# Loads of the input and stores of the output issued by ScalarE instead of SyncE in a fused macaron block (FFN, attention, FFN)

## The chip, the cores and the metric

The kernel runs on one core of a Trainium2 chip. The metric is the device time of one execution in microseconds (us), the median over several runs. Engines are named as in the profile: PE is the matmul engine (PEld its weight loads), DVE is VectorE, ACT is ScalarE, POOL is GpSimd, and SP is SyncE, which computes nothing and here only issues DMAs. "SPq" rows are DMA issues in SP's instruction stream. An engine's instruction stream is in order: what stands behind a waiting instruction waits too.

## What is computed

Input x holds 32 sequences of 512 tokens with 256 features, in float32. Cut to what matters:

```
def ffn(x):                                  # x: layer-normed tokens
    gate = fp4_linear(x, w_gate)             # 256 -> 704; both operands quantized to FP4 in blocks of 16
    y    = fp4_linear(x, w_up)
    return fp4_linear(silu(gate) * y, w_down)  # hidden quantized again, 704 -> 256

def attn(x):
    p = softmax((x Wq' + bq)(x Wk' + bk)' / 16)
    p = eye + p - mean(eye + p)
    return p @ x

x = x + 0.5 * ffn(layernorm(x))
x = x + attn(layernorm(x))
x = x + 0.5 * ffn(layernorm(x))
```

## The kernel before

After a preamble that quantizes, dequantizes and transposes the weights (they stay in SBUF), the program is one software pipeline without a hardware loop. `schedule()` cuts time into **slots**: an iteration `it` for each sequence, with eight slots `j` = 0 to 7 each. In one iteration the pipeline works on several sequences at once: the four token tiles of the first FFN of sequence `it` start in slots 0 to 3, the four tiles of the second FFN of sequence `it-2` in slots 4 to 7, the two attention queries (256 tokens each) of sequence `it-1` in slots 0 and 2. "Fronts" (layernorm, quantization and the transposition of a whole sequence ahead of an FFN) start in slots 0 and 4, the attention front in slot 6. Every engine walks over the same list of slots with an `emit(s, pair)` of its own; `s.tile[4]` is the tile that started four slots earlier, so an entry with a larger age is a later step of the same piece of work. Within a slot the order of an engine's instructions is the order of the `if` statements in its `emit`, written out by hand. Engines meet only in semaphores. DVE numbers its ages four lower than the others: its step `tile[3]` runs at the same time as `tile[7]` of ACT, PE and SP.

**SP.** Per sequence it issues, in emit order, transposes by DMA: `hT` (L521, one for each FFN tile: the hidden tile h_dq turned so that PE can contract over it), `pT` (L507, two for each query: the probabilities), `aT` (L497, two), `xT` (L551, one for each front: f_dq turned for the gate and up products). Two plain DMAs of 512 KB stand between them. The **store** (L527, slot 7) writes the finished sequence from x3 (printed as x_later) to HBM; it stands behind the slot's `hT` and ahead of its first `pT`. It waits for `down_added` of the last tile of the second FFN, which DVE's L1134 signals. The **load** (L541, slot 2) brings the next sequence into one of the two buffers x0 (printed as x); it stands behind the slot's second `pT` and ahead of `xT`. It waits for `down_added` of the last tile of the first FFN of the sequence that held the buffer. Who needs them: ACT waits for the load in slot 7 (`x_loaded`), five slots on; DVE waits for the store of a sequence when it writes the same half of x3 two sequences later (`stored`).

**ACT.** Its slot begins with `h_sigma` (L676), then `p16` high part 0 (L683), the row of layernorm, attention and quantization steps, `h_y` (L748), `h_sh` (L750), `silu` (L838), and ends with `f_sh` (L894), the two Exp of a query (L900, L904) and `s_scale` (L929, which waits for DVE's reciprocal L1125). In slot 7 the last step is `s_scale`, in slot 2 it is `f_sh`.

**DVE.** Of its steps these matter here: `hid` (L1118, reads the PSUM of gate and up and waits for silu), `h_am` (L976), `h_t` (L1022, waits for ACT's h_y), the low parts of the probabilities (L996 and L1002, which need ACT's high parts L683 and L742), `s_nmax` (L1014, waits for PE's scores), and the residual addition (L1134, waits for PE's down product and signals `down_added`).

**PE.** L1226 is the helper for gate/up, scores, attention and projections, L1292 the down product.

Of the kernel before, what the change touches and what calls it, by code (L numbers as in the profile page):

```python
# [31 lines left out]
TILES = TOKENS // P  # L32
# [122 lines left out]
def macaron_kernel(nc, x_in, wq_in, bq_in, wk_in, bk_in, wg_in, wu_in, wd_in, out):  # L155
    slots, info = schedule()
# [5 lines left out]
    x_view = x_in.rearrange("s (t p) d -> s p t d", p=P)  # L162
    out_view = out.rearrange("s (t p) d -> s p t d", p=P)

    ctx = ExitStack()
    with ctx:  # L166
# [10 lines left out]
        x0 = sb("x0", [P, 2, TILES, D])  # L177
        x_later = sb("x_later", [P, 3, 2, TILES, D])
        x1, x2, x3 = (x_later[:, i, :, :, :] for i in range(3))
# [118 lines left out]
        x_loaded = [sig(f"x_loaded{i}", 16) for i in range(2)]  # L298
        stored = [sig(f"stored{i}", 16) for i in range(2)]
# [11 lines left out]
        down_added = sig("down_added", TPP)  # L311
# [154 lines left out]
        @block.sync  # L466
        def _(sp):
            wv = w_raw[:, 0:NG * D].rearrange("p (m c d) -> p m c d", m=2, d=D)
            full = FF // P
            rest = FF - full * P  # L470
            sp.wait_ge(w_zero.sem, 1)
            for m, w in enumerate((wg_in, wu_in)):
                sp.dma_start(wv[:, m, 0:full, :],
                             w[0:full * P, :].rearrange("(c p) d -> p c d", p=P)).then_inc(w_in[0].sem, 16)
                sp.dma_start(wv[0:rest, m, full, :], w[full * P:FF, :]).then_inc(w_in[0].sem, 16)
            sp.dma_start(x0[:, 0, :, :], x_view[0]).then_inc(x_loaded[0].sem, 16)
            dv = w_raw[:, NG * D:].rearrange("p (c f) -> p c f", c=DC)
            wd_view = wd_in.rearrange("(c p) f -> p c f", p=P)
            sp.dma_start(dv[:, :, 0:FF], wd_view).then_inc(w_in[1].sem, 16)
            sp.dma_start(dv[:, :, FF:FWRAP], wd_view[:, :, 0:FWRAP - FF]).then_inc(w_in[1].sem, 16)  # L480
            for m, (w, b) in enumerate(((wq_in, bq_in), (wk_in, bk_in))):
                sp.dma_start(wqk[:, m, :, :], w.rearrange("(c p) d -> p c d", p=P)).then_inc(w_in[2].sem, 16)
                sp.dma_start(bqk[:, m, :], b.rearrange("(c p) -> p c", p=P),
                             allow_slow_non_contiguous=True).then_inc(w_in[2].sem, 16)

            def turn_tokens(b, h, pair):

                if h == 0:
                    sp.wait_ge(xs_hi_done.sem, xs_hi_done.at(b + 1, pair))
                else:  # L490
                    sp.wait_ge(xs_lo_done.sem, xs_lo_done.at(b + 1, pair))
                sp.sem_inc(sp_passed.sem, 1)
                if pair is not None or b >= 1:
                    sp.wait_ge(score_full.sem, score_full.at(2 * QPS * b, pair))
                    sp.sem_inc(sp_passed.sem, 1)
                xs = xs_hi if h == 0 else xs_lo
                sp.dma_start_transpose(aT[:, h, :, :, :].rearrange("p t c k -> p (t c) k"),  # L497
                                       xs[:, :, :].rearrange("p t d -> p (t d)")).then_inc(aT_in.sem, 16)

            def turn_probs(a, i, pair):  # L500

                sp.wait_ge(p_lo_done.sem, p_lo_done.at(2 * a + i + 1, pair))
                sp.sem_inc(sp_passed.sem, 1)
                if pair is not None or a >= 1:
                    sp.wait_ge(out_full.sem, out_full.at((turn_att0, turn_att1)[i][a - 1] + 1, pair))
                    sp.sem_inc(sp_passed.sem, 1)
                sp.dma_start_transpose(pT[:, i, :, :, :].rearrange("p h t k -> p (h t) k"),  # L507
                                       p16[:, i, :, :].rearrange("p h d -> p (h d)")).then_inc(pT_in[i].sem, 16)

            def emit(s, pair):  # L510
                if s.afront[6] is not None:
                    turn_tokens(s.afront[6], 1, pair)
                if s.tile[6] is not None:
                    n = s.tile[6]
                    sp.wait_ge(dl_done.sem, dl_done.at(n + 1, pair))
                    sp.wait_ge(dh_done.sem, dh_done.at(n + 1, pair))
                    sp.sem_inc(sp_passed.sem, 1)
                    if pair is not None or n >= 2:
                        sp.wait_ge(out_full.sem, out_full.at(turn_down[n - 2] + 1, pair))
                        sp.sem_inc(sp_passed.sem, 1)  # L520
                    sp.dma_start_transpose(hT[:, n % 2, :, :], h_dq[:, n % 2, :]).then_inc(hT_in[n % 2].sem, 16)  # L521
                if s.store[7] is not None:
                    b = s.store[7]
                    last = [n for n, (ffn, seq, t) in enumerate(info['tile']) if (ffn, seq, t) == (2, b, TILES - 1)][0]
                    at = b if pair is None else pair * 2 + b
                    sp.wait_ge(down_added.sem, down_added.at(last + 1, pair))
                    sp.dma_start(out_view[at] if pair is None else out_view[bass.ds(at, 1)].rearrange('s p t d -> (s p) t d'),  # L527
                            x3[:, b % 2, :, :]).then_inc(stored[b % 2].sem, 16)
                if s.query[8] is not None:
                    turn_probs(s.query[8], 1, pair)  # L530
                if s.afront[5] is not None:
                    turn_tokens(s.afront[5], 0, pair)
                if s.query[7] is not None:
                    turn_probs(s.query[7], 0, pair)
                if s.load[2] is not None:
                    b = s.load[2]
                    at = b if pair is None else pair * 2 + b
                    if b >= 2:
                        last = [n for n, (ffn, seq, t) in enumerate(info['tile']) if (ffn, seq, t) == (1, b - 2, TILES - 1)][0]
                        sp.wait_ge(down_added.sem, down_added.at(last + 1, pair))  # L540
                    sp.dma_start(x0[:, b % 2, :, :], x_view[at] if pair is None else x_view[bass.ds(at,  # L541
                            1)].rearrange('s p t d -> (s p) t d')).then_inc(x_loaded[b % 2].sem, 16)
                if s.front[6] is not None:
                    f = s.front[6]
                    sp.wait_ge(f_dl_done.sem, f_dl_done.at(f + 1, pair))
                    sp.wait_ge(f_dh_done.sem, f_dh_done.at(f + 1, pair))
                    sp.sem_inc(sp_passed.sem, 1)
                    if pair is not None or f >= 2:
                        sp.wait_ge(gu_full.sem, gu_full.at(3 * TILES * (f - 1), pair))
                        sp.sem_inc(sp_passed.sem, 1)  # L550
                    sp.dma_start_transpose(xT[:, f % 2, :, :, :, :].rearrange('p h t c k -> p (h t c) k'), f_dq[:, :,  # L551
                            :].rearrange('p h d -> p (h d)')).then_inc(xT_in[f % 2].sem, 16)

            walk(sp, slots, emit)
            for i in range(2):
                sp.wait_ge(stored[i].sem, 16 * SEQS // 2)
# [111 lines left out]
        def _(act):  # L668
            a_ = nc.scalar

            def emit(s, pair):
                if s.tile[7] is not None:
                    n = s.tile[7]
# [10 lines left out]
                if s.afront[8] is not None:  # L684
                    b = s.afront[8]
# [5 lines left out]
                if s.afront[5] is not None:  # L691
                    b = s.afront[5]
                    last = [n for n, x in enumerate(info['tile']) if x == (1, b, 3)][0]
# [10 lines left out]
                if s.afront[9] is not None:  # L704
                    b = s.afront[9]
# [5 lines left out]
                if s.afront[8] is not None:  # L711
                    b = s.afront[8]
                    act.wait_ge(q0_copied.sem, q0_copied.at(b + 1, pair))
                    a_.activation(qT_hi[:, 0, :], qT[:, 0, :], ACT.Copy).then_inc(q_hi_done.sem, 1)
                if s.tile[6] is not None:
                    n = s.tile[6]
# [5 lines left out]
                if s.afront[5] is not None:  # L722
                    b = s.afront[5]
# [6 lines left out]
                if s.afront[8] is not None:  # L730
                    b = s.afront[8]
# [11 lines left out]
                if s.tile[6] is not None:  # L743
                    n = s.tile[6]
# [7 lines left out]
                if s.front[4] is not None:  # L752
                    f = s.front[4]
                    ffn, seq = info['front'][f]
# [7 lines left out]
                if s.afront[9] is not None:  # L762
                    b = s.afront[9]
# [5 lines left out]
                if s.afront[3] is not None:  # L769
                    b = s.afront[3]  # L770
# [7 lines left out]
                if s.afront[8] is not None:  # L778
                    b = s.afront[8]
# [143 lines left out]
                if s.query[7] is not None:  # L923
                    a = s.query[7]
                    act.wait_ge(rsum_done.sem, rsum_done.at(a + 1, pair))
                    if pair is not None or a >= 1:
                        act.wait_ge(p_lo_done.sem, p_lo_done.at(2 * a, pair))
                        act.wait_ge(p_hi_done.sem, p_hi_done.at(2 * a, pair))
                    a_.activation(s_scale[:, :], s_rsum[:, :], ACT.Copy, scale=SP).then_inc(scale_done.sem, 1)  # L929

            for u, (at, n) in enumerate(UNITS):
                act.wait_ge(w_xq_done.sem, u + 1)
# [477 lines left out]
```

## Time and profile before

| | |
|---|---|
| median of 3 runs | 2210.73 us (2209.01 to 2218.82) |
| the profiled execution's own time | 2208.55 us |
| its span, first to last instruction | 2206.6 us (1.95 us lie outside it) |
| mean granted TensorE clock | 0.976 |
| busy share of the span | DVE 91%, PE 88%, ACT 78%, PEld 54%, POOL 38% |
| period of the pipeline (start of one store's issue to the next, 300 to 1990 us) | 62.4 to 66.0 us, 26 stores |
| DMA | 64 plain DMAs of 512 KB and 512 transposes |

The busy shares are over the whole span, with a preamble of some 100 us and a drain of some 100 us; the pipeline between them is what a change in the slots acts on. "Idle before, and what ended it" tells which engine was late for which.

### The profile page before, as it was taken

The page shows a single profiled execution, that of the slowest core. Times are in us where ns is not written, and L with a number is a line of the kernel's source. Part 1 is how long each engine was busy: PE and PEld are TensorE (multiplying, and loading weights), DVE is VectorE, ACT ScalarE, POOL GpSimd, SP SyncE. Part 2 cuts the span into 40 slices and gives each one's busy share as a digit, 9 for nine tenths or more (in the row PEclk, how much of TensorE's full clock was granted, in tenths as well). Part 3 has the DMA queues.
Part 4 walks back from the last instruction along what each step waited for, and adds up shares of the span by engine and source line. Part 5 has one row for each costly group of instructions (what it writes and reads, how often), then busy time and mean ns, then how long its engine had stood idle before and what let it go on. Part 6 is the DMA issues. An engine that isn't in the chain of part 4 may idle for free. (4 is left out here: it accounts for less than half of the span.)

```text
span 2206.6 us, 41814 instructions
## 1 busy us (share of the span) xinstructions
PE 1941.3 (88%) x12746; PEld 1193.9 (54%) x12746; DVE 2016.1 (91%) x3961; ACT 1731.2 (78%) x4473; POOL 845.0 (38%) x759
## 2 busy tenths in 40 slices
PE   2578999999999999999999999989999999999865
PEld 2244555555555555555555555555555555555543
DVE  6567999999999999999999999999999999999865
ACT  2468878888888888888888888878888887888751
POOL 3223434334443443344334444443443343434321
PEclk9889999999999999999999999999999999999987
DMA  2134545554554565446555654555555555555432
GB/s 69 36 65 78 109 90 114 113 97 96 110 111 91 110 113 109 97 94 111 106 95 108 114 109 98 100 106 92 111 113 107 102 92 109 106 97 100 97 63 61
DMA packets 741632, 215.21 MB, mean 98 GB/s; under 512 B 706464, under 2 KB 741152, under 8 KB 741408
## 3 DMA queue, kind: packets, MB, share of 16 engines
q1 hardware_dynamic: 741408, 212.54, 50.3%
q8 instruction: 102, 1.67, 0.3%
q14 instruction: 122, 1.00, 0.1%
HBM read 19.53 MB, written 16.78 MB: 16 GB/s over the span
## 5 line engine op out<-in xcount | busy, mean ns | idle before, releaser
L1226 PE MATMUL gu_ps<-wgu_hi,xT 128*128 128x512 f16 (+1 forms) x3072 | 925.4, 366 | 119.8 <-DMA xT<-f_dq 105.0
L569 POOL TENSOR_TENSOR tile_area<-tile_area,h_rs 128x704 f32<-128x704 f32 x256 | 393.2, 1536 | 1090.2 <-DVE h_rs L1070 1090.1
L1226 PE MATMUL gu_ps<-wgu_lo,xT 128*128 128x512 f16 (+1 forms) x1536 | 562.7, 366 | 0.0
L1226 PEld LDWEIGHTS gu_ps<-wgu_hi,xT 128*128 128x128 f16 x3072 | 303.6, 99 | 457.3 <-DMA xT<-f_dq 105.5
L1292 PE MATMUL out_ps<-wd_hi,hT 128*128 128x256 f16 x1536 | 357.4, 277 | 45.2 <-DMA hT<-h_dq 43.6
L1292 PE MATMUL out_ps<-wd_lo,hT 128*128 128x256 f16 x1536 | 357.3, 277 | 0.0
L838 ACT ACTIVATE tile_area<-gu_ps,gu_unit 128x704 f32<-128x704 f32 x256 | 214.9, 839 | 137.2 <-PE gu_ps L1226 135.6
L1118 DVE SCALAR_TENSOR_TENSOR tile_area<-gu_ps,gu_unit,tile_area 128x704 f32<-128x704 f32 x256 | 236.1, 922 | 61.0 <-PE gu_ps L1226 55.6
L1022 DVE SCALAR_TENSOR_TENSOR tile_area<-h_y,tile_area 128x704 f32<-128x704 bf16 x256 | 235.3, 919 | 27.2 <-ACT h_y L748 26.8
L748 ACT ACTIVATE h_y<-tile_area 128x704 bf16<-128x704 f32 x256 | 199.8, 781 | 69.3 <-POOL tile_area L569 69.3
L1226 PEld LDWEIGHTS gu_ps<-wgu_lo,xT 128*128 128x128 f16 x1536 | 151.8, 99 | 144.7 <-issue 6.8
L1226 PE MATMUL out_ps<-xs_hi,pT 128*128 128x256 f16 x1024 | 187.1, 276 | 46.9 <-DMA pT<-p 46.9
L1045 DVE SCALAR_TENSOR_TENSOR h_q<-h_y,tile_area 128x704 f16<-128x704 bf16 x256 | 227.6, 889 | 0.1
L976 DVE TENSOR_REDUCE h_am<-tile_area 128x44 f32<-128x704 f32 x256 | 224.7, 878 | 0.4
L1292 PEld LDWEIGHTS out_ps<-wd_hi,hT 128*128 128x128 f16 x1536 | 152.1, 99 | 92.7 <-DMA hT<-h_dq 61.0
L1292 PE MATMUL out_ps<-wd_late,hT 128*128 128x256 f16 x1280 | 185.8, 277 | 0.0
L1292 PEld LDWEIGHTS out_ps<-wd_lo,hT 128*128 128x128 f16 x1536 | 152.3, 99 | 31.5 <-issue 0.2
L1226 PE MATMUL sc_ps<-aT,qT_hi 128*128 128x512 f16 x512 | 152.2, 379 | 8.4 <-issue 5.4
L631 POOL TENSOR_TENSOR f_xq<-f_xn,f_rs 128x1024 f32<-128x1024 f32 x64 | 123.8, 1934 | 75.9 <-DVE f_rs L1111 75.9
L1226 PEld LDWEIGHTS out_ps<-xs_hi,pT 128*128 128x128 f16 x1024 | 100.9, 99 | 75.5 <-DMA pT<-p 56.6
L1226 PE MATMUL out_ps<-xs_lo,pT 128*128 128x256 f16 x512 | 141.0, 275 | 0.0
L1292 PEld LDWEIGHTS out_ps<-wd_late,hT 128*128 128x128 f16 x1280 | 127.4, 99 | 16.6
(170 smaller groups left out, 3949.6 us busy)
## 6 DMA issues: line engine op xcount, KB each, us to landing
x<-in_L_attn_x SPq DMA_DIRECT2D x32, 512.0 KB, 4.2
out<-x_later SPq DMA_DIRECT2D x32, 512.0 KB, 3.7
hT<-h_dq SPq DMA_TRANSPOSE x256, 3.6
pT<-p SPq DMA_TRANSPOSE x128, 3.3
xT<-f_dq SPq DMA_TRANSPOSE x64, 4.3
w_raw<-in_L_ffn_w_down SPq DMA_DIRECT2D x1, 704.0 KB, 7.4
w_raw<-in_L_ffn_w_gate SPq DMA_DIRECT2D x1, 640.0 KB, 4.5
w_raw<-in_L_ffn_w_up SPq DMA_DIRECT2D x1, 640.0 KB, 5.6
```

The source lines that it names most:

```text
L569: g.tensor_tensor(blocks(h_xq[:, n % 2, :], FB), blocks(hid[:, n % 2, :], FB), per_block(h_rs[:, n % 2, 0:FB], FB), ALU.mult).then_inc(xq_ ...
L631: g.tensor_tensor(blocks(f_xq[:, :], XB), blocks(f_xn[:, :], XB), per_block(f_rs[:, :], XB), ALU.mult).then_inc(f_xq_done.sem, 1)
L748: a_.activation(h_y[:, n % 2, :], h_xq[:, n % 2, :], ACT.Abs, scale=LIFT).then_inc(lifted.sem, 1)
L838: a_.activation(sg[:, n % 2, :], gu_ps[:, 0:FF], ACT.Silu, scale=gu_unit[:, :]).then_inc(silu_done.sem, 1)
L976: v.tensor_reduce(h_am[:, n % 2, 0:FB], blocks(hid[:, n % 2, :], FB), AX.X, ALU.max, apply_absolute_value=True).then_inc(am_done.sem, 1)
L1022: v.scalar_tensor_tensor(out=h_t[:, n % 2, :], in0=h_y[:, n % 2, :], scalar=ROUND_MIN, in1=h_xq[:, n % 2, :], op0=ALU.max, op1=ALU.add).th ...
L1045: v.scalar_tensor_tensor(out=h_q[:, n % 2, :], in0=h_y[:, n % 2, :], scalar=ROUND_MIN, in1=h_t[:, n % 2, :], op0=ALU.max, op1=ALU.subtract ...
L1118: v.scalar_tensor_tensor(out=hid[:, n % 2, :], in0=gu_ps[:, FF:GU], scalar=gu_unit[:, :], in1=sg[:, n % 2, :], op0=ALU.mult, op1=ALU.mult) ...
L1226: ins = t_.matmul(dst, x, y, start=(i == 0), stop=(i == len(todo) - 1))
L1292: ins = t_.matmul(out_bank(turn_down[n]), h, w, start=i == 0, stop=i == len(terms) - 1)
```

## The change

In SP's `emit` the two blocks that issue the store and the load are taken out. In ACT's `emit` the same two blocks, with the same waits, buffers and completion semaphores, are put behind the last `if`, the load first. So SP issues transposes only; ACT issues the load at the end of its slot 2 (behind `f_sh`) and the store at the end of its slot 7 (behind `s_scale`). The very first load (sequence 0, L476, in the preamble) stays on SP, and SP still waits for `stored` at the end of the program. 31 loads and 32 stores move.

```
--- before.py
+++ after.py
@@ -519,27 +519,12 @@
                         sp.wait_ge(out_full.sem, out_full.at(turn_down[n - 2] + 1, pair))
                         sp.sem_inc(sp_passed.sem, 1)
                     sp.dma_start_transpose(hT[:, n % 2, :, :], h_dq[:, n % 2, :]).then_inc(hT_in[n % 2].sem, 16)
-                if s.store[7] is not None:
-                    b = s.store[7]
-                    last = [n for n, (ffn, seq, t) in enumerate(info['tile']) if (ffn, seq, t) == (2, b, TILES - 1)][0]
-                    at = b if pair is None else pair * 2 + b
-                    sp.wait_ge(down_added.sem, down_added.at(last + 1, pair))
-                    sp.dma_start(out_view[at] if pair is None else out_view[bass.ds(at, 1)].rearrange('s p t d -> (s p) t d'),
-                            x3[:, b % 2, :, :]).then_inc(stored[b % 2].sem, 16)
                 if s.query[8] is not None:
                     turn_probs(s.query[8], 1, pair)
                 if s.afront[5] is not None:
                     turn_tokens(s.afront[5], 0, pair)
                 if s.query[7] is not None:
                     turn_probs(s.query[7], 0, pair)
-                if s.load[2] is not None:
-                    b = s.load[2]
-                    at = b if pair is None else pair * 2 + b
-                    if b >= 2:
-                        last = [n for n, (ffn, seq, t) in enumerate(info['tile']) if (ffn, seq, t) == (1, b - 2, TILES - 1)][0]
-                        sp.wait_ge(down_added.sem, down_added.at(last + 1, pair))
-                    sp.dma_start(x0[:, b % 2, :, :], x_view[at] if pair is None else x_view[bass.ds(at,
-                            1)].rearrange('s p t d -> (s p) t d')).then_inc(x_loaded[b % 2].sem, 16)
                 if s.front[6] is not None:
                     f = s.front[6]
                     sp.wait_ge(f_dl_done.sem, f_dl_done.at(f + 1, pair))
@@ -927,6 +912,21 @@
                         act.wait_ge(p_lo_done.sem, p_lo_done.at(2 * a, pair))
                         act.wait_ge(p_hi_done.sem, p_hi_done.at(2 * a, pair))
                     a_.activation(s_scale[:, :], s_rsum[:, :], ACT.Copy, scale=SP).then_inc(scale_done.sem, 1)
+                if s.load[2] is not None:
+                    b = s.load[2]
+                    at = b if pair is None else pair * 2 + b
+                    if b >= 2:
+                        last = [n for n, (ffn, seq, t) in enumerate(info['tile']) if (ffn, seq, t) == (1, b - 2, TILES - 1)][0]
+                        act.wait_ge(down_added.sem, down_added.at(last + 1, pair))
+                    act.dma_start(x0[:, b % 2, :, :], x_view[at] if pair is None else x_view[bass.ds(at,
+                            1)].rearrange('s p t d -> (s p) t d')).then_inc(x_loaded[b % 2].sem, 16)
+                if s.store[7] is not None:
+                    b = s.store[7]
+                    last = [n for n, (ffn, seq, t) in enumerate(info['tile']) if (ffn, seq, t) == (2, b, TILES - 1)][0]
+                    at = b if pair is None else pair * 2 + b
+                    act.wait_ge(down_added.sem, down_added.at(last + 1, pair))
+                    act.dma_start(out_view[at] if pair is None else out_view[bass.ds(at, 1)].rearrange('s p t d -> (s p) t d'),
+                            x3[:, b % 2, :, :]).then_inc(stored[b % 2].sem, 16)
 
             for u, (at, n) in enumerate(UNITS):
                 act.wait_ge(w_xq_done.sem, u + 1)
```

## Rows read from the trace of the kernel before

**Rows 1.** The page, part 1: busy us, share, instructions of each engine.

```profile
PE 1941.3 (88%) x12746; PEld 1193.9 (54%) x12746; DVE 2016.1 (91%) x3961; ACT 1731.2 (78%) x4473; POOL 845.0 (38%) x759
```

**Rows 2.** Windows, all engines: us, busy (instructions), PEclk, DMA share, GB/s.

```profile
core 0: us, PE busy (x) PEld busy (x) DVE busy (x) ACT busy (x) POOL busy (x), PEclk, DMA share, GB/s
...
600.00:800.00 200.00, 186.60 (x1264) 116.75 (x1262) 195.05 (x392) 169.39 (x435) 80.53 (x71) 1.00 0.53 103
```

**Rows 3.** Waits of DVE, 300 to 1990 us: total us, times, longest us.

```profile
DVE tile_area L1022 <- ACT h_y L748: 19.0, 27, 0.8
DVE x_later L1134 <- PE out_ps L1292: 13.0, 25, 1.0
DVE tile_area L1118 <- PE gu_ps L1226: 9.0, 7, 2.4
DVE s_nmax L1014 <- PE sc_ps L1226: 6.2, 7, 1.3
```

**Rows 4.** Waits of SP, 300 to 1990 us.

```profile
SPq L517 <- DVE h_dq L1077: 679.1, 207, 7.6
SPq L547 <- DVE f_dq L1009: 164.6, 53, 4.2
```

**Rows 5.** The store's and the load's lines: duration of the issue, ns min/median/max.

```profile
L527 SPq DMA_DIRECT2D out<-x_later x32: 377/784/1156, 271.2 to 2203.2; - x32
...
L541 SPq DMA_DIRECT2D x<-in_L_attn_x x31: 383/581/1461, 8.1 to 1951.2; - x31
```

**Rows 6.** Timeline of ACT where slot 7 ends: start us, us, instruction, idle before.

```profile
1033.61 0.20 ACT L929 ACTIVATE s_scale<-s_rsum 128x2 f32<-128x2 f32 x1 [0.40 <-DVE s_rsum L1125]
1033.72 0.28 ACT L676 ACTIVATE h_sigma<-h_s,down_unit 128x1 f32<-128x1 f32 x1
1033.90 0.67 ACT L683 ACTIVATE p<-sc_ps,s_scale 128x512 f16<-128x512 f32 x1
...
1034.56 0.67 ACT L742 ACTIVATE p<-sc_ps,s_scale 128x512 f16<-128x512 f32 x1
```

**Rows 7.** Timeline of DVE at the same place.

```profile
1033.41 0.16 DVE L1125 RECIPROCAL s_rsum<-s_sum 128x2 f32<-128x2 f32 x1
...
1033.87 0.88 DVE L976 TENSOR_REDUCE h_am<-tile_area 128x44 f32<-128x704 f32 x1
1034.66 0.75 DVE L996 SCALAR_TENSOR_TENSOR p<-sc_ps,s_scale,p 128x512 f16<-128x512 f32 x1
```

**Rows 8.** Timeline of SP at the same place: issues alone.

```profile
1032.81 1.40 SPq L521 DMA_TRANSPOSE hT<-h_dq  x1
1034.26 0.74 SPq L527 DMA_DIRECT2D out<-x_later  x1
1035.57 1.35 SPq L507 DMA_TRANSPOSE pT<-p  x1
```

**Rows 9.** Timeline of ACT from the end of slot 2.

```profile
1055.84 0.29 ACT L894 ACTIVATE f_sh<-f_s 128x128 bf16<-128x128 f32 x1
1056.04 0.28 ACT L676 ACTIVATE h_sigma<-h_s,down_unit 128x1 f32<-128x1 f32 x1
1056.53 0.42 ACT L698 ACTIVATE a_scrap<-x_later 128x256 f16<-128x256 f32 x1 [0.21 <-DVE x_later L1134]
...
1064.87 0.42 ACT L883 ACTIVATE f_scrap<-x_later 128x256 f16<-128x256 f32 x1 [0.55 <-DVE x_later L1104]
...
1066.05 0.77 ACT L748 ACTIVATE h_y<-tile_area 128x704 bf16<-128x704 f32 x1
```

**Rows 10.** Timeline of DVE over the same stretch.

```profile
1056.02 0.47 DVE L1134 SCALAR_TENSOR_TENSOR x_later<-out_ps,h_sigma,x 128x256 f32<-128x256 f32 x1
...
1067.03 1.22 DVE L1022 SCALAR_TENSOR_TENSOR tile_area<-h_y,tile_area 128x704 f32<-128x704 bf16 x1
```

**Rows 11.** Timeline of SP at the load: issues alone.

```profile
1056.97 1.40 SPq L507 DMA_TRANSPOSE pT<-p  x1
1058.41 0.58 SPq L541 DMA_DIRECT2D x<-in_L_attn_x  x1
1061.11 1.92 SPq L551 DMA_TRANSPOSE xT<-f_dq  x1
```

**Rows 12.** Waits of PE, 300 to 1990 us.

```profile
PE gu_ps L1226 <- DMA xT<-f_dq: 58.5, 50, 2.9
PE out_ps L1226 <- DMA pT<-p: 36.1, 27, 2.4
```

## The prediction

> **What bounds the kernel now.** The page's busy shares come first: DVE leads with 91% of a span that includes preamble and drain [rows 1]. A window inside the pipeline says it better: of 200 us DVE is busy 195.05, PE 186.60, ACT 169.39 [rows 2]. So DVE sets the pace with 2.5% of slack, and ACT has 15% free time on average. That average is no licence to add work to ACT: what counts is whether DVE waits for ACT at the place where work is added. The list of DVE's waits gives what little idle time it has: 47.2 us of 1690 (19.0 + 13.0 + 9.0 + 6.2), some for ACT's h_y, the rest for PE [rows 3]. In that stretch lie 26 stores, one for each period of the pipeline, so DVE waits about 1.8 us a period. SP is no bound: in the same stretch it stands 679 us waiting for DVE's h_dq and 165 us for f_dq [rows 4].
>
> **What the change removes.** SP loses 0.78 us of issue for a store and 0.58 us for a load [rows 5]. What follows the store on SP is pT, issued at 1035.57 when the store's issue has been over since 1035.00 [rows 8]; what follows the load is xT at 1061.11, when the load's issue ended at 1058.99 [rows 11]. Both followers wait for data from DVE, so the freed 1.36 us a period buys no issue time: gain 0.
>
> **What it adds: the store on ACT.** In slot 7 the store stands behind s_scale. Its wait is met a slot earlier, since `down_added` of that tile comes from DVE's slot that runs beside ACT's slot 6. So only the issue counts, and behind it are queued h_sigma and the two high parts of the probabilities. ACT cannot have worked ahead to hide it: s_scale itself had to wait 0.40 us for DVE's reciprocal [rows 6]. Before, the first high part ended at 1033.90 + 0.67 = 1034.57 [rows 6], and DVE's L996, which needs it, started at 1034.66 right behind L976 [rows 7]. The cover is 0.09 us. This spacing repeats at all 26 stores between 300 and 1990 us within 0.02 us.
>
> No DMA issue on ACT is in the trace, so its price is bounded by SP's. The low end is 0.38 us, SP's shortest store; nothing excludes that it is hidden better still, but the in-order stream with a fresh wait just ahead speaks against zero. The high end: SP is issuing hT from 1032.81 to 1034.21 [rows 8], while ACT would start at about 1033.63; if the two must take turns, ACT loses 0.58 us and then 0.78, 1.36 us in all. I take 0.78, the median of the same 512 KB store on SP [rows 5], because the transfer and its descriptors are the same.
>
> DVE then starts L996 later by 0.78 - 0.09, plus the 0.04 us that a wait across engines takes here (reciprocal ends at 1033.57, s_scale starts at 1033.61 [rows 6, 7]): 0.73 us. What DVE does next depends on ACT steps that are shifted by as much, so nothing more is lost and nothing is caught up on ACT's side. What can be caught up is DVE's next wait for PE, at s_nmax: 7 times, 6.2 us in 26 periods [rows 3]. PE does not depend on the late step there, so up to 7 x 0.73 = 5.1 us come back, 0.20 us a period. Net 0.53 us. The last three of the 32 stores fall in the drain, where DVE has idle time, so 29 count: 29 x 0.53 = **15.4 us**.
>
> A rule of the Trainium skill bears on the transfer's side: DMAs issued by different engines run on the same 16 DMA engines and interleave, and issuing from several saves only the sequencer's issue time, usually small (DMA: Bandwidth & Descriptors, Issuing engines are not separate DMA queues). By that rule the moved transfers are worth nothing in themselves, and only the issue time counts; the sum above has the same form without it.
>
> **What it adds: the load on ACT.** In slot 2 it stands behind f_sh, which ends at 1056.13, and waits for `down_added` of DVE's L1134, which ends at 1056.49 [rows 9, 10]. The added wait costs little, as ACT's next long step L698 waits for the same signal until 1056.53 [rows 9]. But h_sigma, which ran inside that wait, now comes behind the issue: L698 starts later by 0.58 [rows 5] plus the 0.18 to 0.20 us by which h_sigma delays its follower (1033.72 to 1033.90 [rows 6]), together 0.76 us. The steps behind it shift until ACT meets its next idle time, 0.55 us ahead of L883 [rows 9]; 0.21 us are left. The next h_y ended at 1066.05 + 0.77 = 1066.82 and DVE's L1022 used it at 1067.03 [rows 9, 10]: 0.21 us of cover, so DVE loses about the 0.04 us of the handover. 29 x 0.04 = **1.2 us**. At the longest load issue, 1.46 us [rows 5], the loss would be 0.92 us each time, 27 us in all; that is the end of the bound, not its middle.
>
> **Transfers that move in time.** The load can now start at 1056.5, 1.9 us earlier than at 1058.41 [rows 11], and on another queue, beside the pT issued at 1056.97 that PE waits for in each period (36.1 us, 27 times [rows 12]). PE may lose some tenths there; it has its next wait, for xT, 1.2 us on average (58.5 over 50 [rows 12]), to give them back from. I take 0. In return xT has no load just ahead of it. That is the rival below.
>
> **Sum.** 15.4 + 1.2 = 16.6 us on the profiled execution's 2208.55 us (span 2206.6 and 1.95 around it): 2225 us. The profiled run is 2.2 us under the median of the three; the same sum on the median gives 2227, and I keep 2225.
>
> **Rivals.**
> *Cheap issue.* At 0.38 us a store costs DVE 0.38 - 0.05 = 0.33 us, less what s_nmax returns (7 x 0.33 over 26 = 0.09): 0.24 x 29 = 7 us, and the load nothing: 2216 us. For it: SP issues this fast when nothing is ahead. Against: that was one store of 32.
>
> *The issues take turns.* If ACT cannot issue while SP issues, the store costs 1.36 us: DVE loses 1.31, gets 0.24 back at most (all of the 6.2 us), 1.07 x 29 = 31 us; a load that meets the pT issue adds a few tenths, up to 8 us in all: 2240 to 2248 us. For it: SP's stores right behind a transposition take 0.78 us against 0.38 alone [rows 5, 8]. Against: both are on one queue there, so the row does not say what another queue would see. The Trainium skill has the descriptor generator locked for exclusive use between start and end of an issue, with a lock wait inside the profiled time (Perfetto Trace Analysis, DMA Instruction — HWDGE). By that rule this rival would hold; no row of before has two issuers.
>
> *Faster: xT freed from the load.* The place is PE's wait for xT ahead of the first FFN, and behind it DVE's waits for PE at L1134 and L1118: 13.0 + 9.0 = 22 us in 26 periods [rows 3], 24.5 us for 29. If the load, whose issue stands 2.7 us ahead of xT's [rows 11], causes these, starting it 1.9 us earlier removes them: with the forecast's own cost 2208.5 + 16.6 - 24.5 = 2200.6, with the cheap issue 2191. It decides from the point where xT's return exceeds the store's 15 us, two thirds of all these waits. Against: a period where xT comes late is not every period (25 and 7 waits, not 52), though a load stands ahead of every such xT, and the xT of the other front has no load ahead; something else must be involved.
>
> That SP's queue isn't relieved at all can't be: both blocks leave its stream. What can be is that the relief has no taker, and this is in the forecast.
>
> **How the numbers follow.** Forecast, 2217 to 2235 us: 0.50. Cheap issue, about 2216: 0.25. Turns, 2240 to 2248: 0.13. Faster, 2191 to 2205: 0.12. The range of 8 in 10 leaves out most of the faster case and the upper part of the turns: 2203 to 2246. A measurement of this kernel tells some 0.5%, 11 us, from no change: slower means above 2221.8, faster below 2199.7. Slower: four fifths of the forecast and all of the turns, 0.40 + 0.13, rounded up for the bound of the load to 0.55. Faster: 0.08. The same: 0.37.
>
> **What would show it.** In the trace after, a DVE wait that is now absent must appear: L996 for ACT's L683, once a period, with 0.6 to 0.7 us (net of the overlap that back-to-back instructions have); ACT's s_scale and h_sigma must stand about 0.8 us further apart in slot 7, with a DMA issue of that length between them. The waits at s_nmax must shrink. The load must leave DVE's L1022 nearly as it is. If the issue row on ACT is 0.4 us, the cheap case holds; if it is over 1.2 us or starts only after hT's issue ends, the turns. If PE's wait for xT falls well under 58.5 us and DVE's waits at L1134 and L1118 go with it, the faster case. The prediction is wrong if DVE's new wait is there and the time does not follow it.

## The result, and the profile after

The change makes the kernel slower: ratio 1.0591, 95% interval 1.056 to 1.0622. Before it is 2209.87 us (median of 4 runs, 2205.64 to 2218.82), after it 2331.32, 2341.84 and 2354.01 us; a fourth run of 2924.03 us, at a granted clock of 0.66, was disturbed and is left out. The forecast was 2225 with a range up to 2246. The profiled execution took 2354.01 us, with a span of 2352.1: 145.5 us more than the profiled execution before.

The page of the kernel after, part 1 (answers to [rows 1]):

```profile
PE 2018.4 (86%) x12746; PEld 1232.1 (52%) x12746; DVE 2020.1 (86%) x3961; ACT 1738.3 (74%) x4473; POOL 856.9 (36%) x759
```

The instructions are the same in number. DVE has nearly the same busy time, 2020.1 instead of 2016.1, in a longer span: DVE waits. PE's busy time grew by 77 us with the same matmuls, so the matmuls became slower; the mean granted clock of the profiled execution is 0.930, before it was 0.976. The same window as in [rows 2], for the kernel after:

```profile
600.00:800.00 200.00, 180.86 (x1159) 111.30 (x1158) 179.88 (x357) 156.94 (x410) 75.46 (x67) 0.95 0.51 98
```

DVE is busy for 179.88 us instead of 195.05, and the granted clock is 0.95 instead of 1.00.

First the step that the prediction priced highest, the issue. The lines of store and load (answers to [rows 5]), and ACT where slot 7 ends (answers to [rows 6]):

```profile
L928 ACTq DMA_DIRECT2D out<-x_later x32: 378/390/393, 274.0 to 2348.7; - x32
```
```profile
L921 ACTq DMA_DIRECT2D x<-in_L_attn_x x31: 374/374/436, 66.5 to 2085.5; - x31
```
```profile
1032.49 0.20 ACT L914 ACTIVATE s_scale<-s_rsum 128x2 f32<-128x2 f32 x1 [0.40 <-DVE s_rsum L1125]
1032.50 0.39 ACTq L928 DMA_DIRECT2D out<-x_later  x1
```

The store's issue takes 0.39 us, half of the 0.78 in the forecast. It begins while SP is issuing hT, as SP's timeline shows (answers to [rows 8]):

```profile
1031.70 1.38 SPq L521 DMA_TRANSPOSE hT<-h_dq  x1
```

So ACT took no turn behind SP. The new wait of DVE is there, L996, and it is small; the large ones are others. DVE's waits of the kernel after, 300 to 2090 us, a stretch of 26 periods as in [rows 3] (a period now lasts 68.7 us on average):

```profile
DVE x_later L1134 <- PE out_ps L1292: 65.2, 76, 2.8
DVE s_nmax L1014 <- PE sc_ps L1226: 37.4, 26, 2.3
DVE tile_area L1118 <- PE gu_ps L1226: 24.9, 27, 1.2
DVE tile_area L1022 <- ACT h_y L733: 20.4, 26, 0.8
DVE x_later L1091 <- PE out_ps L1226: 19.1, 19, 2.4
DVE p L996 <- issue: 6.8, 26, 0.3
```

They sum to 173.8 us against 47.2 before, 4.9 us more in each period; 29 periods of that are 141 of the 145.5 us. All the growth but 6.8 us at L996 and 1.4 us at L1022 is DVE waiting for PE. And PE (same stretch, answers to [rows 12]) waits for transpositions:

```profile
PE out_ps L1226 <- DMA pT<-p: 89.5, 26, 4.7
PE out_ps L1292 <- DMA hT<-h_dq: 53.2, 23, 3.4
PE gu_ps L1226 <- DMA xT<-f_dq: 27.2, 26, 2.6
```

Before, pT had 36.1 us; hT had 10.4 in 12 waits, no row of which stood ahead of the prediction. Two places repeat in nearly every period. The first is in slot 0, where PE needs the hT of slot 7. The view of line L521 for that one issue, in the kernel after:

```profile
L521 SPq DMA_TRANSPOSE hT<-h_dq x1: 1377/1377/1377, 1031.7 to 1031.7; - x1
...
  PE out_ps L1292: 2.1, 1
...
DMA to landing us min/median/max: 5.5/5.5/5.5
```

and the same view of the same hT in the kernel before, where the store stands behind it:

```profile
L521 SPq DMA_TRANSPOSE hT<-h_dq x1: 1396/1396/1396, 1032.8 to 1032.8; - x1
...
DMA to landing us min/median/max: 3.6/3.6/3.6
```

With the store issued 0.8 us behind it on another queue, hT lands 1.9 us later, and PE idles 2.1 us.

The single DMA packets in the trace show what hT waited for (medians of the periods between 300 and 1990 us, counted from hT's issue). Before, the store's first packet moves at 2.86 us, hT's data are through at 3.04 and its last 32 packets, of 4 bytes each, by 3.06; it lands at 3.59. After, the store's first packet moves at 3.01, so no sooner, and hT's data are through at 3.50. But hT's 32 packets of 4 bytes move only from 4.46 to 4.88, when the store's are through as well (4.82), and it lands at 5.58. In between ACT's queue, q10, moves packets and SP's, q1, none (`--dma` of the kernel after, 1035.25 to 1036.00 us: packets, MB, share of the 16 engines' time, over 100% where packets overlap):

```profile
q10 hardware_dynamic: 277, 0.28, 107.2%
```

So the store's packets come no earlier behind hT than before; on a queue of its own the store gets past the end of hT.

The second place is the second pT of slot 2. Now the load is issued on ACT at 1058.74, ahead of pT at 1059.21 (SP's and ACT's issues, kernel after):

```profile
1058.74 0.37 ACTq L921 DMA_DIRECT2D x<-in_L_attn_x  x1
```
```profile
1059.21 1.47 SPq L507 DMA_TRANSPOSE pT<-p  x1
```

This pT lands 5.0 us after its issue, where the same one before [rows 11] landed after 3.2. PE's timeline of the kernel after at both places; the lines of 0.42 us show where the slow stretch begins, the last line where it has ended at the second place:

```profile
1037.29 0.28 PE L1292 MATMUL out_ps<-wd_hi,hT 128*128 128x256 f16 x1 [2.09 <-DMA hT<-h_dq]
...
1037.78 0.42 PE L1292 MATMUL out_ps<-wd_hi,hT 128*128 128x256 f16 x1
...
1064.26 0.28 PE L1226 MATMUL out_ps<-xs_hi,pT 128*128 128x256 f16 x1 [3.02 <-DMA pT<-p]
...
1065.07 0.42 PE L1226 MATMUL out_ps<-xs_lo,pT 128*128 128x256 f16 x1
...
1068.44 0.27 PE L1292 MATMUL out_ps<-wd_hi,hT 128*128 128x256 f16 x1
```

There is a second loss behind the idle time. The same 128x256 matmul takes 0.27 us at the full clock (2.4 GHz) and 0.42 at the half (1.2 GHz); as the rows overlap, the next one starts 0.11 or 0.21 us later. After each of the two waits PE starts at full clock, falls to half within a microsecond, and returns some 3 us later. In windows of 4 us (columns as in [rows 2]):

```profile
1036.00:1040.00 4.00, 2.71 (x15) 1.96 (x16) 3.48 (x8) 3.94 (x12) 1.58 (x2) 0.71 0.44 99
1040.00:1044.00 4.00, 4.00 (x19) 1.93 (x18) 1.66 (x3) 3.67 (x11) 1.38 (x3) 0.86 0.81 151
1064.00:1068.00 4.00, 3.74 (x18) 2.36 (x19) 3.14 (x9) 3.73 (x9) 2.05 (x3) 0.62 0.76 143
1068.00:1072.00 4.00, 4.00 (x27) 2.65 (x26) 2.63 (x5) 2.58 (x11) 1.72 (x1) 0.95 0.98 206
```

The clock missing is 4 x (0.29 + 0.14) = 1.7 us of PE's time at the first place, 4 x (0.38 + 0.05) = 1.7 at the second. The theory that follows, **collision**: a 512 KB copy that starts just ahead of, or beside, a transposition that PE is about to need makes it about 2 us late; PE idles; its clock falls; DVE waits for PE. Before, both copies stood behind these transpositions in SP's queue. The rival, **the issue**: what costs is ACT's lost time, or a second queue as such.

### The profile page after: what moved, and what is told of

Its sections match the earlier page's. It is cut to its first block and busy times, and to the rows that moved or that the text cites. A ratio compares the mean times of both kernels' runs of the same rounds, so it can differ in the third digit from the quotient of the medians.

```text
span 2352.1 us, 41814 instructions
## 1 busy us (share of the span) xinstructions
PE 2018.4 (86%) x12746; PEld 1232.1 (52%) x12746; DVE 2020.1 (86%) x3961; ACT 1738.3 (74%) x4473; POOL 856.9 (36%) x759
## 5 line engine op out<-in xcount | busy, mean ns | idle before, releaser
L1226 PE MATMUL gu_ps<-wgu_hi,xT 128*128 128x512 f16 (+1 forms) x3072 | 942.6, 372 | 82.4 <-DMA xT<-f_dq 74.0
L1226 PE MATMUL gu_ps<-wgu_lo,xT 128*128 128x512 f16 (+1 forms) x1536 | 572.2, 373 | 0.0
L1292 PE MATMUL out_ps<-wd_hi,hT 128*128 128x256 f16 x1536 | 380.2, 288 | 90.7 <-DMA hT<-h_dq 90.6
L1292 PE MATMUL out_ps<-wd_lo,hT 128*128 128x256 f16 x1536 | 380.3, 288 | 0.0
L1226 PE MATMUL out_ps<-xs_hi,pT 128*128 128x256 f16 x1024 | 211.8, 298 | 105.4 <-DMA pT<-p 105.4
L1118 DVE SCALAR_TENSOR_TENSOR tile_area<-gu_ps,gu_unit,tile_area 128x704 f32<-128x704 f32 x256 | 235.7, 921 | 76.9 <-PE gu_ps L1226 73.0
L1022 DVE SCALAR_TENSOR_TENSOR tile_area<-h_y,tile_area 128x704 f32<-128x704 bf16 x256 | 226.4, 884 | 29.4 <-ACT h_y L733 29.0
L1292 PEld LDWEIGHTS out_ps<-wd_hi,hT 128*128 128x128 f16 x1536 | 158.4, 103 | 144.5 <-DMA hT<-h_dq 105.7
L1292 PE MATMUL out_ps<-wd_late,hT 128*128 128x256 f16 x1280 | 194.5, 286 | 0.0
L1226 PEld LDWEIGHTS out_ps<-xs_hi,pT 128*128 128x128 f16 x1024 | 108.0, 105 | 140.8 <-DMA pT<-p 115.4
L1226 PE MATMUL out_ps<-xs_lo,pT 128*128 128x256 f16 x512 | 152.5, 298 | 0.0
```

The source lines that it names most:

```text
L1022: v.scalar_tensor_tensor(out=h_t[:, n % 2, :], in0=h_y[:, n % 2, :], scalar=ROUND_MIN, in1=h_xq[:, n % 2, :], op0=ALU.max, op1=ALU.add).th ...
L1118: v.scalar_tensor_tensor(out=hid[:, n % 2, :], in0=gu_ps[:, FF:GU], scalar=gu_unit[:, :], in1=sg[:, n % 2, :], op0=ALU.mult, op1=ALU.mult) ...
L1226: ins = t_.matmul(dst, x, y, start=(i == 0), stop=(i == len(todo) - 1))
L1292: ins = t_.matmul(out_bank(turn_down[n]), h, w, start=i == 0, stop=i == len(terms) - 1)
```

## The experiments

All are compared with the kernel before, run on the same chip. Waits are those of 300 to 1990 us.

**Each half alone.** `e1_store_act` moves only the store, `e2_load_act` only the load; the other stays on SP as before.

```
# e1_store_act; SP keeps the load         # e2_load_act; SP keeps the store
 a_.activation(s_scale[:, :], ...)          a_.activation(s_scale[:, :], ...)
+if s.store[7] is not None:                +if s.load[2] is not None:
+    act.wait_ge(down_added.sem, ...)      +    act.wait_ge(down_added.sem, ...)
+    act.dma_start(out_view[at], x3[...])  +    act.dma_start(x0[...], x_view[at])
```

> Only the store is issued by ScalarE; the load stays on SyncE. Collision theory: the store's 512 KB now run beside the hT transposition issued 0.8 us earlier, hT lands about 2 us late (5.5 us instead of 3.5), PE idles about 2 us for it and then runs at the lower clock; DVE's waits behind it were about 60 us larger in 26 periods of the changed kernel, 2.3 us a period, so about +70 us (ratio 1.030 to 1.036). Issue-cost theory (ScalarE's 0.39 us ahead of the probabilities is what hurts): 6.8 us of DVE waits in 26 periods, so about +8 us (1.004). The two parts of the change should add up to the whole, 1.059.

> Only the load is issued by ScalarE; the store stays on SyncE. Collision theory: the load starts about 0.5 us ahead of the pT transposition that PE needs 3 us later; pT lands at about 5.1 us instead of 3.6, PE idles 3 us there and then runs at the lower clock; DVE's waits grew by about 52 us in 26 periods, so about +58 us (ratio 1.024 to 1.030). Issue-cost theory: ScalarE has 0.55 us of idle time just behind, so no change (1.000).

Measured: store alone 2275.78 us, ratio 1.0302 (1.0274 to 1.033); load alone 2263.82 us, ratio 1.0242 (1.0207 to 1.0277). PE's waits, first with the store moved, then with the load moved:

```profile
PE out_ps L1292 <- DMA hT<-h_dq: 55.1, 26, 3.4
PE out_ps L1226 <- DMA pT<-p: 37.3, 25, 2.5
```
```profile
PE out_ps L1226 <- DMA pT<-p: 86.6, 29, 5.3
...
PE out_ps L1292 <- DMA hT<-h_dq: 8.4, 8, 1.9
```

PE's wait grows for the one transposition that each copy stands beside, and for no other. The excesses add up to 5.44 of the 5.91 points.

**The old engine, the new order.** `e4_sp_ahead` issues everything on SP, but the store ahead of hT and the load ahead of the second pT.

```
 # SP, each slot
+if s.store[7] is not None:                  # behind hT's waits
+    sp.wait_ge(down_added.sem, ...)
+    sp.dma_start(out_view[at], x3[...])
 sp.dma_start_transpose(hT[...], h_dq[...])
-if s.store[7] is not None: ...
 # turn_probs(s.query[8], 1, pair)
+if s.load[2] is not None: ...               # behind pT's waits
 sp.dma_start_transpose(pT[...], ...)
-if s.load[2] is not None: ...
```

> All issues on SyncE as before, but the store stands between the wait of the slot's hT and its issue, and the load between the wait of the second pT and its issue: one queue, the copy ahead of the transposition. If bytes ahead of or beside an urgent transposition are what costs, hT and pT land 2 us late here too and the time rises by as much as in the changed kernel or more (ratio 1.04 to 1.08). If having two queues is what slows the transposition, here only the 0.6 to 0.8 us of issue delay it (ratio 1.00 to 1.02).

Measured: 2320.96 us, ratio 1.0495 (1.0471 to 1.0519). SP's issues at the load, and PE behind it:

```profile
1043.39 0.64 SPq L520 DMA_DIRECT2D x<-in_L_attn_x  x1
1044.07 1.26 SPq L509 DMA_TRANSPOSE pT<-p  x1
```
```profile
1048.88 0.28 PE L1239 MATMUL out_ps<-xs_hi,pT 128*128 128x256 f16 x1 [3.44 <-DMA pT<-p]
```

Without one DMA on ACT five sixths of the loss are there. A second queue is not needed for it; the order of the copy and the transposition is enough. A part of this is plain issue time: the transposition is now issued behind the copy, hT 0.4 us and pT 0.7 us. Counted from its own issue, hT lands after 4.6 us and pT after 4.8 (medians).

**The new engine, another time.** `e5_act_clear` issues both copies on ACT, but where no transposition that PE is short of is near: the store in slot 1 ahead of `silu`, the load in slot 6 behind the copy of qT. `e6_sp_clear` issues both on SP at the top of the same two slots, ahead of the wait for h_dq.

```
 # e5_act_clear, ACT
 a_.activation(..., bias=c_col[:, 1:2]).then_inc(q1_copied.sem, 1)
+if s.load[6] is not None: ... act.dma_start(x0[...], x_view[at])
 ...
+if s.store[9] is not None: ... act.dma_start(out_view[at], x3[...])
 if s.tile[4] is not None:                   # silu
 # e6_sp_clear, SP, top of emit
+if s.store[9] is not None: ... sp.dma_start(out_view[at], x3[...])
+if s.load[6] is not None: ... sp.dma_start(x0[...], x_view[at])
```

> Both copies are issued by ScalarE, as in the change, but at places of its order where no transposition is under way that PE is about to wait for: the store two slots later, ahead of silu in slot 1 (in the trace before some 10 us after the old store, with 1.6 us until the next hT issue), the load four slots later, behind the second qT copy in slot 6 (with some 5 us until the next hT issue, and 3 to 8 us ahead of its use). Collision theory: the loss goes, 0 to +10 us for the issue of 0.39 us ahead of silu (ratio 0.995 to 1.005). Issue-cost or two-queue theory: 20 us and more stay (over 1.01).

> Both copies stay on SyncE and move to clear times: the store to the top of slot 1, the load to the top of slot 6, each ahead of the slot's hT wait. This is the rival that forecast a gain: xT has no load ahead of it any more. If the load ahead of xT caused DVE's waits for PE at the residual addition and at hid (22 us in 26 periods), 10 to 24 us go (ratio 0.989 to 0.995). If something else made xT late, nothing changes (0.997 to 1.003).

Measured: on ACT 2207.36 us, ratio 0.9994 (0.9983 to 1.0005); on SP 2208.26 us, ratio 0.9996 (0.9985 to 1.0006). Where the time is right the issuing engine costs nothing that these runs resolve (0.1%). Nothing is gained either. PE's wait for xT in `e6_sp_clear`:

```profile
PE gu_ps L1226 <- DMA xT<-f_dq: 56.6, 49, 2.8
```

No load stands ahead of xT any more, and PE's wait for xT stays at 56.6 us against 58.5 before. The load is not what makes xT late. What does is open; no run here was made for it.

**How much is the clock.** `e3_warm` is the kernel after, with matmuls that compute nothing used (24 ahead of PE's wait for pT in slot 3, 16 ahead of that for hT in slot 0), into a PSUM bank that the next product overwrites. For this both waits move behind the wait for that bank.

```
+if s.j == 3: keep_busy(out_bank(turn_att1[a]), 24)
 pe.wait_ge(pT_in[1].sem, ...)
+if s.j == 0: keep_busy(out_bank(turn_down[n]), 16)
 pe.wait_ge(hT_in[n % 2].sem, ...)
```

> The changed kernel, with filler products on PE in the two places where it waits late: 24 matmuls of 128x256 (about 2.6 us) into the attention's own PSUM bank ahead of the wait for the second pT in slot 3, and 16 (about 1.75 us) into the down product's bank ahead of the wait for hT in slot 0; the real product overwrites them. They compute nothing that is used. If the lower granted clock after the two waits is a part of the loss (about 3.3 us at half speed after each, 1.6 us of PE time each), the clock stays up there and the loss falls from 130 us to 50 to 90 us (ratio 1.023 to 1.04). If lateness alone costs, nothing changes (1.055 to 1.065).

Measured: 2288.68 us, ratio 1.0358 (1.0332 to 1.0384); the mean granted clock of the profiled execution is 0.977, against 0.930 in the kernel after and 0.976 before. Of 5.91 points 2.33 go with the clock, two fifths, some 51 us; 3.58, some 79 us, are the waiting itself. Where a filler runs on past the landing it costs time, so the clock's share is, if anything, more than this.

**How much is the size, how much the issue.** Both are `e1_store_act` with a smaller store: `e7_store_quarter` writes one tile of four, 128 KB; `e9_store_rows` writes 16 partitions of that tile, 16 KB. The rest of the output is left out.

```
-act.dma_start(out_view[at], x3[:, b % 2, :, :])
+act.dma_start(out_view[at][:, TILES - 1:TILES, :], x3[:, b % 2, TILES - 1:TILES, :])        # e7
+act.dma_start(out_view[at][0:16, TILES - 1:TILES, :], x3[0:16, b % 2, TILES - 1:TILES, :])  # e9
```

> As with the store alone on ScalarE, at the same place and time, but it writes one of the four token tiles, 128 KB instead of 512 KB; the other three are not written. Collision theory: the delay of hT is that of the bytes beside it, about a quarter, 0.5 us of 2 us, which mostly fits into PE's slack there: ratio 1.000 to 1.010 instead of 1.030. If a second queue or the issue itself delays hT, most of 1.030 stays.

> The store alone on ScalarE at the end of slot 7, as in the full store run, but it writes 16 of the 128 partitions of one of the four tiles, 16 KB instead of 512 KB; the rest of the output is left out. Nothing of size is left to collide with the transposition beside it, so what remains is the issue itself. If the issue costs what the trace of the full store shows (0.38 us on ScalarE, DVE waits of about 6.8 us in 26 periods at L996), DVE loses at most 0.26 us x 29 = 7.6 us: ratio 1.000 to 1.005, PE's wait for hT back to about 10 us in the stretch from 300 to 2090 us, and the quarter store's excess over this run is then the collision of 128 KB. If any copy on a second queue disturbs a transposition, whatever its size, the ratio stays near the quarter store's 1.011.

Measured: 2233.67 us, ratio 1.0113 (1.0096 to 1.0131), a little above its expected range; and 2220.58 us, ratio 1.0039 (1.0023 to 1.0055). PE's wait for hT, first with 128 KB:

```profile
PE out_ps L1291 <- DMA hT<-h_dq: 27.3, 26, 2.6
```

then with 16 KB:

```profile
PE out_ps L1291 <- DMA hT<-h_dq: 13.3, 22, 2.0
```

DVE's new wait (here L995) hardly depends on the size, 6.8 us with 512 KB, 5.7 and 5.2 with the smaller stores. PE's does: 55.1, 27.3, 13.3 us, and 10.4 before. The hT beside the store lands after 5.6, 4.4 and 3.7 us (medians), and 3.6 before. So the 16 KB store has hardly any collision left and prices the issue, 0.39 points, 8.6 us. The rest of the store's 3.02 points is the collision, and a quarter of the bytes costs 0.74 of its 2.63 points, about in proportion.

**Beside a transposition that is not urgent.** `e8_store_slot0` issues the whole store on ACT one slot later, at the end of slot 0, beside the hT of that slot.

```
-if s.store[7] is not None: ...
+if s.store[8] is not None: ...
```

> The store alone on ScalarE, one slot later, at the end of slot 0. There too it runs beside an hT transposition (issued about 1 us ahead) and the slot's second pT, but PE needs those some 4 us after they land. Theory that a collision costs only when PE is about to wait for the transposition: ratio 0.998 to 1.006, although hT lands 1 to 2 us later. If any collision costs, about 1.03 as at the end of slot 7.

Measured: 2241.12 us, ratio 1.0143 (1.0125 to 1.0161). Expected was about no change, so this missed. The store of one period is issued at 1118.3; SP's timeline there, and the view of line L521 and of line L507 for the next issue of each:

```profile
1118.35 2.18 SPq L521 DMA_TRANSPOSE hT<-h_dq  x1
1120.71 2.00 SPq L507 DMA_TRANSPOSE pT<-p  x1
```
```profile
DMA to landing us min/median/max: 6.6/6.6/6.6
```
```profile
L507 SPq DMA_TRANSPOSE pT<-p x1: 1996/1996/1996, 1120.7 to 1120.7; - x1
...
  PE out_ps L1226: 2.2, 1
...
DMA to landing us min/median/max: 5.3/5.3/5.3
```

The hT beside the store lands after 6.6 us in the period shown, 5.3 in the median, instead of 3.6, and PE's waits for hT stay at 10.2 us: that part held. But the slot's second pT pays. It is issued 0.2 us behind hT, whose issue now takes 2.18 us: of 25 such hT between 470 and 2030 us, 20 take 1.99 us or more, where the median of all hT away from a store is 1.38. And the store, which lands 3.6 us after its issue in most periods, is still under way when pT starts. PE's first matmul on this pT waits 2.2 us. All of PE's waits for pT, 36.1 us in 27 before, grow to

```profile
PE out_ps L1226 <- DMA pT<-p: 65.4, 43, 3.0
```

and 22 us of these stand at the pT behind the store. So every transposition until the copy has ended has to be looked at, not the nearest alone.

## Why the prediction was wrong

The sign held, the price did not: by the ratio 0.0591 x 2210 = 131 us instead of 16.6.

**The step that failed** is "Transfers that move in time". It saw that the load would start beside the pT that PE waits for and said "PE may lose some tenths there"; it expected them back at the wait for xT and ended with "I take 0". Alone, this moved load costs 2.42 points, 54 us. PE lost (86.6 - 36.1) / 26 = 1.9 us each time, the lateness of pT, which had no slack: PE was already waiting for it before (PE's timeline, kernel before):

```profile
1060.27 0.28 PE L1226 MATMUL out_ps<-xs_hi,pT 128*128 128x256 f16 x1 [1.18 <-DMA pT<-p]
```

What came back at xT (58.5 us down to 25.2 with the load alone) did not undo the rest: DVE's waits at L1134, L1118 and L1091 went from 22 us to 31.8 + 23.9 + 17.7 = 73 with the load alone:

```profile
DVE x_later L1134 <- PE out_ps L1292: 31.8, 39, 1.6
DVE tile_area L1118 <- PE gu_ps L1226: 23.9, 25, 1.2
...
DVE x_later L1091 <- PE out_ps L1226: 17.7, 17, 3.1
```

The same part looked at no transposition beside the store. The hT issued just ahead of it [rows 8] landed 3.6 us after its issue, at 1036.4, and PE took it up at 1036.75 (PE's timeline, kernel before), 0.35 us of slack for a delay of 1.9:

```profile
1036.75 0.27 PE L1292 MATMUL out_ps<-wd_hi,hT 128*128 128x256 f16 x1
```

The store alone costs 3.02 points, of which 2.63 are this and the rest the issue.

**The store's issue** was mis-sized by half: 0.39 us instead of 0.78, and DVE's wait at L996 is 0.26 instead of 0.73. The run with 16 KB measured 8.6 us for it (0.23 to 0.55 points, 5 to 12 us), against 15.4 in the sum and 7 in *Cheap issue*. That rival had this step right, and its total, 2216, was farther off still. The return at s_nmax did not come: DVE's waits there grew from 6.2 to 37.4 us (35.2 with the store alone), as PE's scores stand behind the late hT and in the half clock. (300 to 1990 us holds 27 starts of a store and 26 whole periods, where the prediction counts 26 stores; no term of the sum changes by more than 0.01 us a period.)

**The load's issue on ACT**, 1.2 us in the sum, holds as far as it shows: DVE's L1022 stands at 20.4 us in 26 waits against 19.0 in 27. **SP's relief is worth nothing**, as the sum had it: with both copies on ACT at clear times the ratio is 0.9994.

*The issues take turns*, as the forecast put it, is refuted by the timeline: ACT's issue starts 0.80 us after that of hT on SP, which lasts 1.38, and takes 0.39. The Trainium skill's exclusive lock with its lock wait (Perfetto Trace Analysis, DMA Instruction — HWDGE) is not to be seen in these rows. (Where both issues begin together, as in `e8_store_slot0`, SP's is the one that gets longer; whether that is a lock was not tested.) *Faster: xT freed from the load* had its sign in the trace, PE's wait for xT fell to 27.2 us, and still the mechanism is refuted: with no load ahead of xT and no collision elsewhere that wait stays at 56.6. In the kernel after, the xT that had stood behind the load lands 4.3 us after its issue instead of 4.6 (medians); for the rest the wait fell because PE came later, held up by pT.

The rule of the Trainium skill that the prediction drew on (DMA: Bandwidth & Descriptors, Issuing engines are not separate DMA queues) agrees with the trace in this: on ACT's queue the store's packets still met those of hT, side by side from 3.01 to 3.50 us behind hT's issue. What the prediction took from it, that "the moved transfers are worth nothing in themselves", does not follow. A copy takes from the transfer beside it, and here it held up the end of that transfer most. Within SP's queue what was issued first was through first: hT landed after 3.6 us with the store behind it, after 5.5 with the store beside it, although the store's first packet moved no sooner.

The closing sentence, "wrong if DVE's new wait is there and the time does not follow it", is what happened: 0.26 us at L996 and 4.9 us a period in all.

## What to carry to other kernels

Before a DMA is moved, to another engine or only along the same stream, list the transfers that will be in flight beside it, and for each the slack between its landing and its first use; a delay of some 2 us for 512 KB is to be set against that slack, over the copy's whole flight. In this kernel a queue that held the urgent transfer first and the bulk copy second gave a priority for free, and a second queue took it away. If PE is what waits, price the slow matmuls behind the wait too: here they were two fifths of the loss.

## What the runs showed that was not expected

- A copy of 512 KB delays a transposition that is issued 0.8 us ahead of it on another queue (landing after 5.5 us instead of 3.6), one issued 0.5 us behind it on another queue (5.0 instead of 3.2), and one issued 0.7 us behind it on the same queue (4.8, in `e4_sp_ahead`). An hT issued 1.1 us ahead of the load on ACT lands only 0.3 us late (3.9, median).
- Where ACT's issue of a copy began within 0.05 us of SP's issue of a transposition, SP's mostly took 0.6 us longer or more.
- The same store is issued in 0.39 us on ACT where SP needed 0.78 behind a transposition; 16 KB take 0.32, so the size hardly matters to the issue.
- The length of one wait does not tell whether the clock falls. Waits of 2.09 and 3.02 us were followed by half clock in the kernel after, while in the kernel before 2.51 us for xT was followed by 128x512 matmuls of 0.39 us, full speed (timeline of PE, kernel before):

```profile
1067.09 0.39 PE L1226 MATMUL gu_ps<-wgu_hi,xT 128*128 128x512 f16 x1 [2.51 <-DMA xT<-f_dq]
```

  and so were the 3.44 us of `e4_sp_ahead`, whose next matmuls take 0.27 us. What decides it was not tested.
